# The last graph layer of a GNN kernel: scatter to both halves of the PSUM rows, and seven chunks of a round looked up on TensorE where there were six

## The chip, the cores and the metric

One NeuronCore of a Trainium2 chip runs the whole program. The metric is the device time of one execution in microseconds. All data are float32 except where bf16 is named. A node array has 6250 rows of 64 features; there are 200000 edges, sorted by their destination.

## The reference, cut to what matters

```python
def _L3_gnn_ref(x, edge_index, edge_attr, W_e, b_e, W_gin, b_gin, gamma, beta):
    e = edge_attr @ W_e + b_e
    src, dst = (edge_index[0], edge_index[1])
    msg = jax.nn.relu(x[src] + e)
    agg = jax.ops.segment_sum(msg, dst, num_segments=x.shape[0])
    h = ((1.0 + EPS_GIN) * x + agg) @ W_gin + b_gin
    mean = jnp.mean(h, axis=0)
    var = jnp.var(h, axis=0)
    h = (h - mean) * jax.lax.rsqrt(var + BN_EPS) * gamma + beta
    return jax.nn.relu(h)
...
    x = _layernorm(x + _L0_gnn_ref(...))
    x = _layernorm(x + _L1_gnn_ref(...))
    x = _layernorm(x + _L2_gnn_ref(...))
    x = _layernorm(x + _L3_gnn_ref(...))
```

Four layers run one after the other, each on the result of the one before. The change touches the last one: for each edge a row of `x` is fetched by the edge's source, the edge's own product is added, a relu taken, and the result summed by destination; the sums then go through `W_gin`.

## The kernel before, in words

**Tiling.** The edges are padded to 196 groups of 1024. A group is 8 chunks (`C`) of 128 edges, one edge to a partition. Four groups (`RING`) are a round, so a round has 32 chunks and there are 49 rounds (`ROUNDS`). The nodes lie in 49 tiles of 128 rows (`NT`).

**Two ways to fetch a source row.** Most chunks are fetched by GpSimd: one indirect DMA for each chunk of 128 rows (`gathers`, L494) into the slot `xg[:, r, c]` of the ring. The chunks named in `LOOKED` (L69) are looked up on TensorE instead, a round ahead, by the class `Lookup` (L535 on). VectorE makes from the source numbers of the looked up chunks of one round a key (`keys`, L580 to L585), and from the key for each of the 49 node tiles a one-hot matrix in bf16 (`search`, L595, 128 columns for each chunk, 768 for six). TensorE multiplies each chunk's 128x128 match with the tile's rows, which are split into three bf16 parts and so 192 columns wide (`look`, L615). The sum over the 49 tiles stands in PSUM, two chunks (a pair) to a bank, and VectorE adds the three parts into `xg` (`choose`, L634), one reduction for each pair. `LOOKED_UP` (L70) says how many of the list each layer takes: 4 in the first layer, 6 in the last. The other two layers have no lookup of this kind. The 49 tiles are cut into 8 pieces of 6, the last of 7; a step of the ring looks up two pieces, and the matches have two buffers, so that VectorE may search one piece while TensorE multiplies the other.

In the first round every chunk is gathered, 32 of them; in the 48 others 26 are (6, 6, 7 and 7 in the four groups), and the six others come from the lookup of the round before.

**One step of the ring in the last layer** (L1622 to L1704), on each engine:

- SyncE loads the indices of a group and its edge attributes, and once a round the source numbers of the chunks to be looked up (L561), spread over all partitions.
- GpSimd waits for the indices and for the slot to be free: a group's gathers may start when the group four before it has been summed (`need(pool, rows_used, ...)`). Then it issues them one after another.
- TensorE: the edge product of group n (L1649, one f32 matmul of 512 columns), the lookup's piece 2r, the scatter of group n - 1 (L1642), the lookup's piece 2r + 1. The scatter is 8 f32 matmuls, one for each chunk: the messages of 128 edges (64 columns) are the weights, the one-hot of their destinations within a window of 80 nodes streams, and all 8 add into the rows 0 to 63 of one PSUM bank.
- VectorE: the one-hot of group n (L509), the search of a piece of the next round, the search of the piece after it, at r = 3 also the keys of the round after the next; then the addition of the scatter of group n - 1 to `node_sum` at its window (L1683), the sum of edge product and fetched rows (L1701), and at r = 3 the choosing.
- ScalarE: the relu (L1664).

In the last round nothing is looked up any more (`ahead` is false). Each f32 matmul shows as two records of a load and a multiply each; a bf16 one as one.

**After the loop**: 49 f32 matmuls, one for each tile, multiply `node_sum[0:64]` with `W_gin` (L1726), and the norms follow. `Wgin` is loaded once at the start of the program, among the other weights, whose semaphore VectorE waits for at L322 with the count `S_W_ALL`. The whole of `node_sum`, 128 partitions, is set to zero when the first and the second layer have read it, and rows 0 to 63 hold the features by node; the last layer starts from the node's own features in these rows.

The core of the scatter and of what frees a slot:

```python
for c in range(C):
    last = nc.tensor.matmul(pG[0:D, 0:W], msg[:, b, c, :], hot[:, b, c, :], start=(c == 0), stop=(c == C - 1))
...
need(pool, rows_used, RING * i + r - (RING - 1))
```

Of the kernel before, what the change touches and what calls it, by code (L numbers as in the profile page):

```python
# [24 lines left out]
ALU = mybir.AluOpType  # L25
# [3 lines left out]
P = 128  # L29
W = 80  # L30
# [35 lines left out]
GPASSES_MAX = -(-(N + 1) // min(w for w, _, _ in SEGS))  # L66
FAR = 1.0e6

LOOKED = ((0, C - 1), (1, C - 1), (2, C - 1), (3, C - 1), (0, C - 2), (1, C - 2))  # L69
LOOKED_UP = (4, 0, 0, 6)  # L70


def gathered_chunks(layer, r):
# [57 lines left out]
def build_program(nc, x, src, src_looked_up, dst, edge16, edge64, We2, be2, Wm2, bm2, eps2, gamma2, beta2,  # L131
                  w_i, w_j, W_e, b_e, W_gin, b_gin, gamma3, beta3, out):
    with ExitStack() as ctx:
# [45 lines left out]
        WeBD = sb("WeBD", [P, P])  # L179
        WmBD = sb("WmBD", [P, P])  # L180
        W3BD = sb("W3BD", [P, C * D])
        Wgin = sb("Wgin", [D, D])
        be_col = sb("be_col", [P, 1])
        bm_parts = sb("bm_parts", [3, C * D], bf16)
        ones_parts = sb("ones_parts", [3, P], bf16)
# [17 lines left out]
        with ExitStack() as ps:  # L203
# [13 lines left out]
            steps = sb("steps", [1, P], f32, ps)  # L217
            s_idx, s_zero, s_w, s_iota, s_v = (sem(n, ps) for n in ("s_idx", "s_zero", "s_w", "s_iota", "s_v"))
            s_norm = sem("s_norm", ps)
            S_W_ALL = 16 * (1 + 8 + 2 + C + 2 + 4 + C)  # L220
            wsq = sb("wsq", [P, D], f32, ps)
            bm_rows = sb("bm_rows", [3, C * D], f32, ps)
            bm_rest = sb("bm_rest", [3, 2, C * D], f32, ps)
# [5 lines left out]
            with nc.Block() as block:  # L229
                @block.sync  # L230
                def _(sp):
                    sp.dma_start(dst_i[:, :], dst.rearrange("(q e) -> q e", q=Q)).then_inc(s_idx, 16)
                    sp.dma_start(src_i[:, :], src.rearrange("(q e) -> q e", q=Q)).then_inc(s_idx, 16)
                    sp.dma_start(xn[:, :, :], x.rearrange("(t p) d -> p t d", p=P)).then_inc(s_w, 16)
                    given = {"gamma2": gamma2, "beta2": beta2, "w_i": w_i, "w_j": w_j, "b_e": b_e,
                             "b_gin": b_gin, "gamma3": gamma3, "beta3": beta3}
                    for name, v in given.items():
                        sp.dma_start(vec[name][:, :], v.partition_broadcast(P)).then_inc(s_w, 16)
                    sp.dma_start(eps_col[:, :], eps2.partition_broadcast(P)).then_inc(s_w, 16)
                    sp.dma_start(Wgin[:, :], W_gin).then_inc(s_w, 16)  # L240
                    for c in range(C):
                        sp.dma_start(bm_rows[:, c * D:(c + 1) * D], bm2.partition_broadcast(3)).then_inc(s_w, 16)
                    for h in range(2):
                        sp.dma_start(be_col[h * D:(h + 1) * D, :], be2.unsqueeze(1)).then_inc(s_w, 16)
                    sp.wait_ge(s_zero, 4)
                    for h in range(2):
                        at = slice(h * D, (h + 1) * D)
                        sp.dma_start(WeBD[at, at], We2).then_inc(s_w, 16)
                        sp.dma_start(WmBD[at, at], Wm2).then_inc(s_w, 16)
                    for c in range(C):  # L250
                        sp.dma_start(W3BD[c * D3:(c + 1) * D3, c * D:(c + 1) * D], W_e).then_inc(s_w, 16)
                    sp.wait_ge(s_w, S_W_ALL)

# [1357 lines left out]
        with ExitStack() as ls:  # L1611
# [5 lines left out]
            pG = bank[1]  # L1617
            pE = [bank[2], bank[3]]
            in_window = bank[4][:, 0:W]
            lookup = Lookup(3, ls, "summed", [wide[:, 0:BANK], wide[:, BANK:2 * BANK], bank[5]])  # L1620
            with nc.Fori(0, npasses):
                with nc.Block() as block:  # L1622
                    load = edge_loads(3, idx, attr, edge16)
                    gather = gathers(3, xg, idx)

                    @block.sync
                    def _(sp):
                        lookup.load(sp, 1)
                        load(sp, S["e_product"], lambda i: lookup.load(sp, i + 2) if ahead(i) else None, peel_last=True)

                    @block.gpsimd
                    def _(pool):
                        gather(pool, S["summed"])

                    @block.tensor
                    def _(pe):
                        def scatter(n, b):
                            pe.wait_ge(S["msg_done"], n + 1)
                            pe.wait_ge(S["hot_done"], n + 1)
                            need(pe, S["added"], n)  # L1640
                            for c in range(C):
                                last = nc.tensor.matmul(pG[0:D, 0:W], msg[:, b, c, :], hot[:, b, c, :], start=(c == 0), stop=(c == C - 1))  # L1642
                            last.then_inc(S["scattered"], 1)

                        def step(i, r):
                            n, b = RING * i + r, r % 2
                            pe.wait_ge(ring_sems["attr_in"][r], 16 * (i + 1))
                            need(pe, S["summed"], n - 1)
                            nc.tensor.matmul(pE[b][:, :], attr[:, r, :], W3BD[:, :], start=True, stop=True).then_inc(S["e_product"], 1)  # L1649
                            if ahead(i):  # L1650
                                lookup.look(pe, i + 1, 2 * r)
                            if not (isinstance(n, int) and n == 0):
                                scatter(n - 1, 1 - b)
                            if ahead(i):
                                lookup.look(pe, i + 1, 2 * r + 1)
                        pe.wait_ge(S["split"], 5)
                        over_groups(pe, step, lambda: scatter(G - 1, 1), peel_last=True)

                    @block.scalar
                    def _(act):  # L1660
                        def step(i, r):
                            n, b = RING * i + r, r % 2
                            act.wait_ge(S["summed"], n + 1)
                            nc.scalar.activation(msg[:, b].rearrange("p c d -> p (c d)"), msg[:, b].rearrange("p c d -> p (c d)"),  # L1664
                                                 ACT.Relu).then_inc(S["msg_done"], 1)
                        over_groups(act, step)

                    @block.vector
                    def _(dve):
                        windows = Windows(1)  # L1670
                        show_iota(dve, in_window)
                        lookup.keys(dve, 1)
                        lookup.split_rows(dve, rows[:, 1])
                        lookup.search(dve, 1, 0)

                        def last_window(i):
                            if isinstance(i, int) and i == ROUNDS:
                                windows.load(i)
                        def add(n, r):
                            at = windows.of(r, 1)  # L1680
                            dve.wait_ge(S["scattered"], n + 1)
                            need(dve, S["added"], n)
                            nc.vector.tensor_tensor(node_sum[0:D, at], node_sum[0:D, at], pG[0:D, 0:W], ALU.add).then_inc(S["added"], 1)  # L1683

                        def step(i, r):
                            n = RING * i + r
                            need(dve, S["scattered"], n - 1)
                            one_hot(hot, i, r, in_window).then_inc(S["hot_done"], 1)
                            if ahead(i):
                                lookup.search(dve, i + 1, 2 * r + 1)  # L1690
                            if ahead(i):
                                lookup.search_next(dve, i, r)
                            if r == 0:
                                windows.load(i)
                            if not (isinstance(n, int) and n == 0):
                                add(n - 1, r)

                            dve.wait_ge(ring_sems["gathered"][r], gathered_by(3, i, r))
                            need(dve, S["chosen"], lookup.pairs * i)
                            dve.wait_ge(S["e_product"], n + 1)  # L1700
                            nc.vector.tensor_tensor(msg[:, r % 2].rearrange("p c d -> p (c d)"), pE[r % 2][:, :],  # L1701
                                                    xg[:, r].rearrange("p c d -> p (c d)"), ALU.add).then_inc(S["summed"], 1)
                            if ahead(i) and r == RING - 1:
                                lookup.choose(dve, i + 1, xg)  # L1704
                        over_groups(dve, step, lambda: add(G - 1, 0), last_window, peel_last=True)
                next_pass(3)


        with ExitStack() as ls:
# [10 lines left out]
            with nc.Block() as block:  # L1720
                @block.tensor
                def _(pe):
                    for j, t0 in enumerate(range(0, NT, 8)):
                        need(pe, s_hused, j - 1)
                        for t in range(t0, min(t0 + 8, NT)):
                            last = nc.tensor.matmul(bank[2 + j % 2][:, (t - t0) * D:(t - t0 + 1) * D], node_sum[0:D, t * P:(t + 1) * P],  # L1726
                                                    Wgin[:, :], start=True, stop=True)
                        last.then_inc(s_h, 1)
                    pe.wait_ge(s_part, 1)
# [90 lines left out]
```

## Time and profile before

| | |
|---|---|
| median of 3 runs | 6526.57 us (6526.45 to 6527.16) |
| the profiled execution's own time | 6525.8 us |
| its span in the profile | 6524.0 us |
| TensorE busy over the span | 5492.7 us, 84% |
| VectorE busy | 4353.5 us, 67% |
| ScalarE busy | 3408.6 us, 52% |
| GpSimd busy | 4135.9 us, 63% |
| the last layer's loop | about 4798 to 6440 us of the span |

Shares over the whole span mix four layers with different limits; what the change touches lies in the last quarter. The engines are PE (TensorE's multiplies), PEld (its weight loads, which run beside them), DVE (VectorE), ACT (ScalarE), POOL (GpSimd) and SP (SyncE). L615 is line 615 of the kernel. A line of a group gives its count, its busy time, the mean of one in ns, and after the bar the idle time of the engine just before it with what ended it; "issue" is idle time that ended with no other engine's event. The busy time of GpSimd counts an indirect DMA's issue, not the gap that follows it.

### The profile page before, as it was taken

The page shows a single profiled execution, that of the slowest core. Times are in us where ns is not written, and L with a number is a line of the kernel's source. Part 1 is how long each engine was busy: PE and PEld are TensorE (multiplying, and loading weights), DVE is VectorE, ACT ScalarE, POOL GpSimd, SP SyncE. Part 2 cuts the span into 40 slices and gives each one's busy share as a digit, 9 for nine tenths or more (in the row PEclk, how much of TensorE's full clock was granted, in tenths as well). Part 3 has the DMA queues.
Part 4 walks back from the last instruction along what each step waited for, and adds up shares of the span by engine and source line. Part 5 has one row for each costly group of instructions (what it writes and reads, how often), then busy time and mean ns, then how long its engine had stood idle before and what let it go on. Part 6 is the DMA issues. An engine that isn't in the chain of part 4 may idle for free. (4 is left out here: it accounts for less than half of the span.)

```text
span 6524.0 us, 160514 instructions
## 1 busy us (share of the span) xinstructions
PE 5492.7 (84%) x51847; PEld 4828.1 (74%) x51847; DVE 4353.5 (67%) x14262; ACT 3408.6 (52%) x9378; POOL 4135.9 (63%) x4341
## 2 busy tenths in 40 slices
PE   6999999999927777777777776999969999999995
PEld 5888888888727666676666663778859999899995
DVE  7666666666665555555555559998877777777776
ACT  5777777777726656656666655899920000000000
POOL 5777777777737777777777750000047777777773
PEclk8999999999956666666767668999989999999997
DMA  2222222222221111111111110000012222222221
GB/s 68 63 62 65 62 63 65 62 63 63 60 40 27 27 27 27 27 27 27 27 27 27 27 21 1 0 0 0 0 39 46 44 46 46 46 46 46 47 46 27
DMA packets 313522, 250.74 MB, mean 38 GB/s; under 512 B 181215, under 2 KB 207920, under 8 KB 313136
## 3 DMA queue, kind: packets, MB, share of 16 engines
q0 software_dynamic: 135168, 139.49, 13.2%
q1 hardware_dynamic: 178292, 110.49, 6.2%
q8 instruction: 32, 0.52, 0.0%
q14 instruction: 30, 0.25, 0.0%
HBM read 244.77 MB, written 4.86 MB: 38 GB/s over the span
## 5 line engine op out<-in xcount | busy, mean ns | idle before, releaser
L494 POOL DMA_INDIRECT xg<-table,idx x2848 | 2724.3, 957 | 975.8 <-issue 860.9
L494 POOL DMA_INDIRECT xg<-in_x,idx x1376 | 1338.0, 972 | 424.5 <-issue 417.3
L595 DVE TENSOR_SCALAR match<-tile_key 128x512 bf16<-128x512 bf16 (+1 forms) x4716 | 1298.7, 345 | 371.9 <-PE bank L615 348.9
L615 PEld LDWEIGHTS wide<-split,match 128*128 128x128 bf16 x14112 | 1159.0, 98 | 239.4 <-issue 189.6
L615 PE MATMUL wide<-split,match 128*128 128x192 bf16 x14112 | 1294.4, 247 | 0.0
L1664 ACT ACTIVATE msg<-msg 128x512 f32<-128x512 f32 x196 | 123.5, 630 | 1517.4 <-DVE msg L1701 1517.4
L615 PE MATMUL bank<-split,match 128*128 128x192 bf16 x9408 | 902.0, 246 | 0.0
L1079 PE MATMUL bank<-ident,mask 128*80 128x128 f32 x1568 | 373.9, 419 | 534.7 <-ACT mask L1152 534.7
L615 PEld LDWEIGHTS bank<-split,match 128*128 128x128 bf16 x9408 | 787.8, 98 | 0.0
L1424 ACT CAST counts<-bank 128x550 bf16<-128x550 f32 (+3 forms) x982 | 695.7, 738 | 106.6 <-PE bank L1355 99.1
L1079 PEld LDWEIGHTS bank<-ident,mask 128*80 128x80 f32 x1568 | 263.0, 181 | 597.1 <-ACT mask L1152 440.0
L509 DVE TENSOR_TENSOR hot<-bank,dst_rel 128x640 f32<-128x640 f32 x588 | 480.1, 817 | 272.0 <-PE bank L1086 262.4
L796 ACT ACTIVATE apart<-iota,src_lo 128x128 bf16<-128x128 f32 x1568 | 613.4, 391 | 0.0
L1362 PE MATMUL bank<-split,counts 128*128 128x192 bf16 x4802 | 539.6, 247 | 0.5 <-ACT counts L1424 0.5
L1533 POOL TENSOR_TENSOR node_sum<-node_sum,block_sum 64x128 f32 x98 | 49.6, 506 | 764.9 <-ACT block_sum L1407 764.9
L1143 ACT COPY kept<-xg 128x520 f32<-128x520 f32 x196 | 122.4, 625 | 760.2 <-DMA xg<-table,idx 760.2
L797 ACT ACTIVATE apart<-iota,src_hi 128x49 bf16<-128x49 f32 x1568 | 509.6, 325 | 0.0
L1355 PE MATMUL bank<-cell_hot,lo_hot 128*128 128x275 bf16 (+3 forms) x1964 | 426.7, 300 | 92.5 <-DVE cell_hot L1489 70.5
L1489 DVE TENSOR_SCALAR cell_hot<-cells,round_key 128x196 bf16<-128x196 f16 (+3 forms) x1568 | 499.1, 318 | 0.0
L1072 PEld LDWEIGHTS bank<-cols,hotT 80*128 80x128 f32 x3136 | 476.1, 239 | 3.8 <-DVE cols L1194 0.2
L1362 PEld LDWEIGHTS bank<-split,counts 128*128 128x128 bf16 x4802 | 422.7, 98 | 64.0 <-ACT counts L1424 0.7
L1072 PE MATMUL bank<-cols,hotT 80*128 80x2 f32 x3136 | 460.2, 278 | 0.0
(285 smaller groups left out, 8457.8 us busy)
## 6 DMA issues: line engine op xcount, KB each, us to landing
attr<-in_edge_attr SPq DMA_DIRECT2D x196, 256.0 KB
xg<-table,idx POOLq DMA_INDIRECT x2848
xg<-in_x,idx POOLq DMA_INDIRECT x1376
src_b<-in_src_looked_up SPq DMA_DIRECT2D x49, 384.0 KB
src_b<-in_src_looked_up SPq DMA_DIRECT2D x49, 256.0 KB
attr<-in_edge_attr SPq DMA_DIRECT2D x196, 64.0 KB
idx<-in_src SPq DMA_DIRECT2D x588, 4.0 KB
si_all<-si_row SPq DMA_DIRECT2D x1, 3136.0 KB, 11.3
```

What stands on the lines that cost most here:

```text
L494: nc.gpsimd.indirect_dma_start(xg[:, r, c, 0:D + (layer == 1)], None, table[layer][:, :], bass.IndirectOffsetOnAxis(ap=idx[:, r, c:c + 1], ...
L509: return nc.vector.tensor_tensor(hot[:, r % ring], in_window.unsqueeze(1).to_broadcast([P, C, W]), col.unsqueeze(2).to_broadcast([P, C, W] ...
L595: last = nc.vector.tensor_scalar(self.match[:, j % 2, t - PIECES[j][0], :], self.tile_key[:, :], float(t + 1), None, ALU.is_equal)
L615: last = nc.tensor.matmul(self.at[c], self.match[:, j % 2, t - PIECES[j][0], c * P:(c + 1) * P], self.split[:, t].rearrange("p k d -> p (k ...
L796: nc.scalar.activation(apart[:, c, 0:P], iota0[:, :], ACT.Abs, bias=src_lo[:, col], scale=-1.0)
L797: last = nc.scalar.activation(apart[:, c, P:P + NT], iota0[:, 0:NT], ACT.Abs, bias=src_hi[:, col], scale=-1.0)
L1072: last = nc.tensor.matmul(pL[:, 2 * c:2 * c + 2], hotT[:, b, c * P:(c + 1) * P], cols2[:, :], start=True, stop=True)
L1079: last = nc.tensor.transpose(pK[c // 4][0:W, (c % 4) * P:(c % 4 + 1) * P], mask[:, c, :], ident[:, :])
L1355: last = nc.tensor.matmul(pC[b][:, h * BANK:h * BANK + cols], lo_hot[:, b, h if UNIT[s] == 2 else 0, :], cell_hot[:, b, h * cols:(h + 1) * ...
L1362: last = nc.tensor.matmul(pB[par][:, 0:3 * D], counts[:, par, t, :], split[:, t].rearrange("p k d -> p (k d)"), start=(t == 0), stop=(t == ...
L1424: nc.scalar.copy(to, from_.rearrange("p h (y w) -> p h y w", w=w)).then_inc(g_kept, 1)
L1489: last = nc.vector.tensor_scalar(cell_hot[:, b, h * cols:(h + 1) * cols], cells[:, 0:cols], round_key[:, par, g:g + 1], None, ALU.is_equal)
```

## The change

The list of looked up chunks gets a seventh entry, the last but one chunk of the ring's third group, and the last layer takes all seven. A fourth PSUM bank (`bank[0]`, free in this layer) takes it. The even chunks of a group are scattered to the rows 0 to 63 of the PSUM bank and the odd ones to rows 64 to 127, each half with a start and a stop of its own. The addition to `node_sum` takes all 128 partitions, so that its two halves hold a part of the sum each, and the product with `W_gin` contracts over 128 rows with `W_gin` loaded twice, one above the other. The first layer still takes four chunks of the list.

```diff
-LOOKED = ((0, C - 1), (1, C - 1), (2, C - 1), (3, C - 1), (0, C - 2), (1, C - 2))
-LOOKED_UP = (4, 0, 0, 6)
+LOOKED = ((0, C - 1), (1, C - 1), (2, C - 1), (3, C - 1), (0, C - 2), (1, C - 2), (2, C - 2))
+LOOKED_UP = (4, 0, 0, 7)
...
-        Wgin = sb("Wgin", [D, D])
+        Wgin = sb("Wgin", [P, D])
...
-            S_W_ALL = 16 * (1 + 8 + 2 + C + 2 + 4 + C)
+            S_W_ALL = 16 * (1 + 8 + 1 + 2 + C + 2 + 4 + C)
...
-                    sp.dma_start(Wgin[:, :], W_gin).then_inc(s_w, 16)
+                    for h in range(2):
+                        sp.dma_start(Wgin[h * D:(h + 1) * D, :], W_gin).then_inc(s_w, 16)
...
-            lookup = Lookup(3, ls, "summed", [wide[:, 0:BANK], wide[:, BANK:2 * BANK], bank[5]])
+            lookup = Lookup(3, ls, "summed", [wide[:, 0:BANK], wide[:, BANK:2 * BANK], bank[5], bank[0]])
...
                             for c in range(C):
-                                last = nc.tensor.matmul(pG[0:D, 0:W], msg[:, b, c, :], hot[:, b, c, :], start=(c == 0), stop=(c == C - 1))
+                                at = (c % 2) * D
+                                last = nc.tensor.matmul(pG[at:at + D, 0:W], msg[:, b, c, :], hot[:, b, c, :], start=(c < 2), stop=(c >= C - 2))
...
-                            nc.vector.tensor_tensor(node_sum[0:D, at], node_sum[0:D, at], pG[0:D, 0:W], ALU.add).then_inc(S["added"], 1)
+                            nc.vector.tensor_tensor(node_sum[:, at], node_sum[:, at], pG[:, 0:W], ALU.add).then_inc(S["added"], 1)
...
-                            last = nc.tensor.matmul(bank[2 + j % 2][:, (t - t0) * D:(t - t0 + 1) * D], node_sum[0:D, t * P:(t + 1) * P],
+                            last = nc.tensor.matmul(bank[2 + j % 2][:, (t - t0) * D:(t - t0 + 1) * D], node_sum[:, t * P:(t + 1) * P],
                                                     Wgin[:, :], start=True, stop=True)
```

## Rows read from the trace of the kernel before

**Rows 1.** Windows, last loop: length, busy PE, PEld, DVE, ACT, POOL, clock, DMA share, GB/s.
```profile
4820.00:6440.00 1620.00, 1607.95 (x17640) 1446.11 (x17640) 1236.79 (x3283) 123.52 (x196) 1225.71 (x1271) 1.00 0.22 46
```

**Rows 2.** Who waited for whom, 5600 to 6200 us: total us, times, longest.
```profile
POOL xg L494 <- issue: 140.8, 462, 0.3
DVE match L595 <- PE bank L615: 130.4, 108, 2.0
...
PEld wide L615 <- issue: 39.4, 137, 0.3
```

**Rows 3.** Line L585, last layer: min/median/max ns, first and last start.
```profile
L585 DVE SCALAR_TENSOR_TENSOR tile_key<-lo_b,part,tile_b x48: 1017/1019/1021, 4851.7 to 6413.4; 128x768 bf16<-128x768 int32 x48
```

**Rows 4.** Timeline of TensorE, 5715.4 to 5725.5 us: start, us from first to last, what.
```profile
5716.73 2.48 PE L615 MATMUL wide<-split,match 128*128 128x192 bf16 x28
5719.05 1.32 PE L615 MATMUL bank<-split,match 128*128 128x192 bf16 x14
5720.21 1.05 PE L1649 MATMUL bank<-W3BD,attr 128*128 128x512 f32 x2
5721.09 2.15 PE L615 MATMUL wide<-split,match 128*128 128x192 bf16 x24
5723.07 1.16 PE L615 MATMUL bank<-split,match 128*128 128x192 bf16 x12
5724.16 1.32 PE L1642 MATMUL bank<-hot,msg 128*64 128x80 f32 x16
5725.41 0.26 PE L615 MATMUL wide<-split,match 128*128 128x192 bf16 x1
...
5724.16 1.16 PEld L1642 LDWEIGHTS bank<-hot,msg 128*64 128x64 f32 x16 [0.16 <-issue]
```

**Rows 5.** Groups by form, 5600 to 6200 us: count, busy us, mean ns, idle before.
```profile
L494 POOL DMA_INDIRECT xg<-table,idx x473 | 456.6, 965 | 144.1 <-issue 140.8 <-DVE msg L1701 3.4
...
L595 DVE TENSOR_SCALAR match<-tile_key 128x768 bf16<-128x768 bf16 x887 | 282.9, 387 | 134.5 <-PE bank L615 130.4 <-DVE tile_key L585 4.1
...
L1642 PEld LDWEIGHTS bank<-hot,msg 128*64 128x64 f32 x1161 | 84.2, 137 | 11.3 <-issue 11.3
```

**Rows 6.** Timeline of the loop's end, in the last round.
```profile
6416.74 0.67 DVE L1701 TENSOR_TENSOR msg<-bank,xg 128x512 f32<-128x512 f32 x1
...
6431.79 0.94 POOL L494 DMA_INDIRECT xg<-table,idx  x1 [0.30 <-issue]
6434.83 0.69 DVE L1701 TENSOR_TENSOR msg<-bank,xg 128x512 f32<-128x512 f32 x1 [5.06 <-DMA xg<-table,idx]
```

**Rows 7.** Groups by form, VectorE, 300 to 900 us (the first layer).
```profile
L595 DVE TENSOR_SCALAR match<-tile_key 128x512 bf16<-128x512 bf16 x823 | 190.8, 303 | 4.1 <-DVE tile_key L585 4.1
```

**Rows 8.** Timeline of TensorE's loads in the first layer, two stretches.
```profile
1001.29 1.00 PEld L615 LDWEIGHTS bank<-split,match 128*128 128x128 bf16 x12
1002.28 1.19 PEld L738 LDWEIGHTS bank<-hot,msg 128*65 128x65 f32 x16
...
1008.90 0.36 PEld L744 LDWEIGHTS wide<-key_hot 128*128 128x128 bf16 x8
1009.19 0.94 PEld L615 LDWEIGHTS wide<-split,match 128*128 128x128 bf16 x12
```

**Rows 9.** Timeline of TensorE's multiplies in the second layer.
```profile
3512.74 1.85 PE L1072 MATMUL bank<-cols,hotT 80*128 80x2 f32 x16
3514.45 0.43 PE L1092 MATMUL bank<-topD,ones 80*128 80x80 f32 x2
```

**Rows 10.** Line L1726, after the loop: min/median/max ns, first and last start.
```profile
L1726 PE MATMUL bank<-Wgin,node_sum x98: 417/418/461, 6447.0 to 6467.8; 64*128 64x64 f32 x98
```

**Rows 11.** Timeline of the program's start, SyncE's queue and VectorE.
```profile
18.52 0.53 SPq L240 DMA_DIRECT2D Wgin<-in_L_gnn_W_gin  x1
...
41.68 0.35 DVE L324 CAST bm_part<-bm_rows 3x512 bf16<-3x512 f32 x1
```

**Rows 12.** Timeline of VectorE just after the round's end of rows 4.
```profile
5721.91 1.88 DVE L595 TENSOR_SCALAR match<-tile_key 128x768 bf16<-128x768 bf16 x6
```

## The prediction

> **What bounds the kernel now.** Only the last layer's loop changes, so the first view is the busy time of its stretch alone, 4820 to 6440 us. There TensorE is busy for 1608 of 1620 us at a granted clock of 1.00, 2.4 GHz, while VectorE is busy for 1237, GpSimd for 1226 and ScalarE for 124 [rows 1]. A busy TensorE alone proves little, so the waits come next: VectorE waits 130 us in 600 for TensorE's lookups, and TensorE's queue waits for no other engine for long; what it has is "issue", 39 us in pieces of at most 0.3 [rows 2]. Nor do GpSimd's waits name anybody: 462 of them are "issue" of 0.3 us, the gap that follows every gather [rows 2]. So two engines look full, and the question is which one sets the round.
>
> A round is 4 groups of 8 chunks. The key step at L585 runs once a round, 48 times between 4851.7 and 6413.4 [rows 3]: (6413.4 - 4851.7) / 47 = 33.23 us a round. TensorE's own pieces must add up to that if it is the bound, and they do [rows 4]: 28 and 14 lookups from 5716.73 to 5720.21 are 42 in 3.48 us, 82.9 ns each, and 294 a round make 24.37; the edge product holds it from 5720.21 to 5721.09, 0.88, four times 3.52; the scatter goes from 5724.16 to 5725.41, 1.25, and the 12 lookups ahead of it take 1.09 where 12 x 0.0829 = 0.99 was due, so it costs 1.25 + 0.10 = 1.35, four times 5.40 [rows 4]. Sum 33.29 against 33.23. GpSimd needs 26 gathers of 965 ns and 144.1 / 473 = 305 ns of gap [rows 5]: 26 x 1.27 = 33.0. TensorE is the bound, GpSimd 0.2 us behind it, and neither can pay for the other: work taken from GpSimd gains at most the end of the layer, work put on TensorE is paid in full.
>
> **Part 1: the seventh chunk on TensorE.** It adds 49 lookups to each of 48 rounds, 2352 x 82.9 ns = **+195.0 us**, all on the path. In exchange one of 26 gathers goes: 48 x 1.27 = 61 us of GpSimd, which nothing in the middle of the layer waits for; cost and gain there nil. At the end it counts. The last sum (6434.83) waited 5.06 us for its gathers, the last of them issued at 6431.79 [rows 6]. With 4 us to spare each round GpSimd will be as far ahead as the ring allows: the last group's seven gathers may then start when the group four before it has been summed (6416.74 + 0.67 = 6417.4), end 7 x 1.27 = 8.9 later at 6426.3, and land the 2.1 us later that the rows show, 6428.4, before the sum's own turn at 6434.83 - 5.06 = 6429.8. So the wait goes: **-5.1 us**. Next late is then TensorE's and VectorE's own last round.
>
> VectorE's part grows too. A match of 768 costs 387 ns and one of 512 costs 303 [rows 5, 7], so 128 more cost 42 ns, 49 x 42 = 2.1 us a round; the keys and the choosing, at their share, add some 0.6. VectorE goes from 1237 / 1620 = 76% to about 81% of a longer round [rows 1]. Hidden, if it keeps its lead where a round ends, which is a rival below. The longer index load goes on a queue that nobody waits for. The fourth pair's bank was free in this layer.
>
> **Part 2: the scatter to two halves.** The same 16 load-and-multiply pairs (8 chunks, two passes each), but odd chunks go to columns 64 to 127 of the array. What it saves is the open number, since no matmul of the trace writes at row 64 of PSUM. Now the loads follow each other at (1.16 - 0.137) / 15 = 68 ns, a single load being 137 [rows 4, 5], so the stream is 16 x 68 = 1.09 of the 1.35 us. The rest, 0.26, is the switch into and out of a 64-column tile: the scatter of the first layer, 65 columns wide, starts its loads right as the last lookup's load ends (1001.29 + 1.00), and the 64-column one comes after 0.16 us of nothing [rows 4, 8]. That stays.
>
> The bounds of the saving. Upper end, the halves overlap fully: both passes of a chunk go to the same half, so each chunk can overlap its second pass with the next one's first, 9 steps in place of 16, 9 x 68 = 0.61 us; the issue allows it, as eight pairs of 49 columns went by from 1008.90 to 1009.19, 36 ns each [rows 8]. It saves 0.48. Middle, the multiplies overlap but the f32 loads come one after another: 16 pairs with 128-column f32 weights and only 2 moving columns took 3512.74 to 3514.45, 107 ns each [rows 9], half of it for 64 columns, 53; 16 x 53 = 0.85, saving 0.24. Lower end: nothing, 0; and below nothing, if the loads stop hiding. I take the mean of the first two, 0.36 us, since loads and multiplies of one half both hide today but two passes in a row still share a half. Over the 4 x 48 = 192 groups of the bound stretch: **-69 us**.
>
> On that number the Trainium skill, "TensorEngine Tiling (Array Packing)", section "Key Properties", says that different tiles can execute their loads and matmuls in parallel, and its overview gives up to 2x for a dimension of 64 or less. Half of the whole 1.35 us would be 192 x 0.67 = 129 us, an estimate by that page, and the time 6587; no row here shows two tiles at once.
>
> **Parts of no cost.** The product after the loop has the same 98 records, at most 461 ns each [rows 10]; with 128 in place of 64 rows they have as many columns to load and to stream. The add to the sums takes 128 in place of 64 partitions of the same 80 columns. The second load of the weights is one more DMA of 0.53 us at 18.52, over 20 us ahead of VectorE's first use of that group of loads at 41.68 [rows 11].
>
> **Sum.** +195.0 - 69 - 5.1 = +120.9 us. The profiled execution took 6525.8 us, the median of the runs is 6526.6, 0.8 more: 6525.8 + 120.9 + 0.8 = **6647.5 us**, slower by 1.9%. A round would be 33.23 + 4.06 - 1.44 = 35.85 us.
>
> **Rivals.**
> 1. *Full overlap*, 0.48 saved: 192 x 0.48 = 92, +98, **6624**, and 6608 if a third of the 0.26 us of switching went too. For it: issue at 36 ns. Against it: passes of a chunk in one half, and f32 loads at 53 ns. Chance 0.25.
> 2. *No overlap*, because the array takes the pairs in turn whatever half they name (the change not doing what it says): 195 - 5.1 = +189.9, **6717**. For it: no row shows an overlap of matmuls. Chance 0.21.
> 3. *Loads no longer hidden* when the half changes: each pair takes 53 + 68 = 121 ns, the stream 1.94, and 192 x 0.85 = 163 are added: **6880**. Against it: loads in the same rows and columns hide today. Chance 0.05. The Trainium skill, "TensorE: Matmul & The Clock Gate", section "The mechanism", speaks for it: a load overlaps a running matmul only where its row group differs, and here no row group does. This trace disagrees with that rule already, at 68 ns a pair.
> 4. *VectorE is late where a round ends.* The second search of a new round is done at 5721.91 + 1.88 = 5723.79 and its lookup starts at 5725.41, 1.62 us later [rows 4, 12]. VectorE gets some 1.4 us more in the stretch before it (19 matches at 42 ns and the 0.6 of keys and choosing), TensorE 19 lookups more and two shorter scatters, +0.85; the margin stays at about 1.1. If it were gone by 1 us each round, +48: **6695**. Chance 0.04.
> 5. *GpSimd set the round all along* (the faster side). Then the round becomes 25 x 1.27 = 31.75, and 48 x 1.48 = 71 us go: **6456**. For it: 33.0 is close to 33.23, and the last sum waited for a gather. It decides only if TensorE too gets under 31.75, which wants 33.23 + 4.06 - 31.75 = 5.54 us a round off four scatters that cost 5.40 in all. Chance 0.02.
>
> **How the numbers follow.** My forecast has 0.42, the rivals 0.57, and 0.01 is left for within 0.2%, which is about what a measurement of this kernel can tell from no change. Slower: 0.42 + 0.25 + 0.21 + 0.05 + 0.04 = 0.97. The forecast's own range is 6624 to 6670. The 8-in-10 range must take in rival 2 (6717 and a few us for the spacing of a lookup), rival 4 and rival 1 to its lower end: 6608 to 6722. It leaves out rivals 3 and 5.
>
> **What would show it.** Right: rounds of 35 to 36.5 us between the key steps; 9408 + 2352 lookups into banks other than the wide one, still 82 to 83 ns apart; TensorE without waits; the scatter's 16 records in less than 1.25 us, about 0.9; GpSimd now idle some 4 us a round, released by the sum at L1701; no wait for gathers at the last sum. Wrong: TensorE waiting for a match or a sum, a scatter of 0.5 us or of 2, a lower granted clock, or a round below 33.2, which no account of TensorE's pieces here allows.

## The result, and the profile after

The changed kernel takes 6607.56 us (median of 4 runs, 6605.23 to 6608.01) against 6526.86 us: 1.0123 times as long, with a 95% interval of 1.0108 to 1.0138. It is slower, as forecast, but by 81 us and not by 121, and the time lies 0.4 us under the lower end of the range. In the profiled executions the span went from 6524.0 to 6605.9 us, 81.9 more.

First the windows of the loop and of 600 us in its middle, with the columns of [rows 1]:

```profile
4820.00:6520.00 1700.00, 1692.78 (x19976) 1531.06 (x19976) 1321.98 (x3330) 122.85 (x195) 1226.63 (x1224) 1.00 0.20 44
5600.00:6200.00 600.00, 600.00 (x7107) 544.09 (x7105) 466.35 (x1182) 42.83 (x68) 428.37 (x427) 1.00 0.20 44
```

TensorE is busy throughout at a granted clock of 1.00, as in [rows 1]. Its queue again waits for nobody for long, and GpSimd now has waits of its own: 16.3 us for the sum, and "issue" of up to 2.0 us where it was 0.3 (who waited for whom, 5600 to 6200 us, beside [rows 2]):

```profile
POOL xg L495 <- issue: 155.5, 404, 2.0
DVE match L596 <- PE bank L616: 126.4, 103, 2.4
PEld wide L616 <- issue: 37.8, 132, 0.3
POOL xg L495 <- DVE msg L1703: 16.3, 23, 1.0
```

The key step runs once a round, as in [rows 3] (the view of its line):

```profile
L586 DVE SCALAR_TENSOR_TENSOR tile_key<-lo_b,part,tile_b x48: 1150/1152/1153, 4855.7 to 6504.9; 128x896 bf16<-128x896 int32 x48
```

(6504.9 - 4855.7) / 47 = 35.09 us a round, where it was 33.23. What a group costs TensorE is in its timeline, beside [rows 4]:

```profile
5716.35 2.15 PE L616 MATMUL wide<-split,match 128*128 128x192 bf16 x24
...
5718.34 1.65 PE L616 MATMUL bank<-split,match 128*128 128x192 bf16 x18
...
5719.83 1.05 PE L1651 MATMUL bank<-W3BD,attr 128*128 128x512 f32 x2
...
5722.69 1.65 PE L616 MATMUL bank<-split,match 128*128 128x192 bf16 x18
...
5724.27 0.61 PEld L1644 LDWEIGHTS bank<-hot,msg 128*64 128x64 f32 x16 [0.16 <-issue]
5724.27 0.77 PE L1644 MATMUL bank<-hot,msg 128*64 128x80 f32 x16
...
5724.98 0.26 PE L616 MATMUL wide<-split,match 128*128 128x192 bf16 x1
```

The 42 lookups from 5716.35 to 5719.83 are 82.9 ns each, unchanged. The scatter is what moved: 5724.27 to 5724.98 is 0.71 us, and the 18 lookups ahead of it take 1.58 where 18 x 0.0829 = 1.49 was due, so it costs 0.80 us against 1.35 (that is also the median of 148 scatters between 5000 and 6300 us). The 16 loads, 136 ns each, follow each other at (0.61 - 0.136) / 15 = 32 ns on average; before it was 68. One by one they start in pairs, 7 ns apart within a pair and 69 ns from pair to pair, as two halves do that each keep the old pace. So 4 x (1.35 - 0.80) = 2.2 us a round are saved and 4.06 added: 33.23 + 4.06 - 2.2 = 35.09, the measured round.

The gathers and the search, in the groups by form (beside [rows 5]):

```profile
L495 POOL DMA_INDIRECT xg<-table,idx x427 | 428.8, 1004 | 171.9 <-issue 155.5 <-DVE msg L1703 16.3
L596 DVE TENSOR_SCALAR match<-tile_key 128x896 bf16<-128x896 bf16 x842 | 288.7, 410 | 130.2 <-PE bank L616 126.4 <-DVE tile_key L586 3.9
```

A gather takes 1004 ns where it took 965. And the end of the layer, the timeline beside [rows 6]; the last sum now waits 1.26 us for its rows, not 5.06:

```profile
6508.51 0.68 DVE L1703 TENSOR_TENSOR msg<-bank,xg 128x512 f32<-128x512 f32 x1
...
6517.45 0.94 POOL L495 DMA_INDIRECT xg<-table,idx  x1 [0.30 <-issue]
...
6520.62 0.69 DVE L1703 TENSOR_TENSOR msg<-bank,xg 128x512 f32<-128x512 f32 x1 [1.26 <-DMA xg<-table,idx]
...
6522.03 1.34 PE L1644 MATMUL bank<-hot,msg 128*64 128x80 f32 x16 [3.05 <-ACT msg L1666]
6528.94 1.32 PE L1728 MATMUL bank<-Wgin,node_sum 128*128 128x64 f32 x5 [5.57 <-PEq L447]
```

The last scatter of the kernel before, and the windows at the end of both layers, before and after:

```profile
6436.23 2.40 PE L1642 MATMUL bank<-hot,msg 128*64 128x80 f32 x16 [6.83 <-ACT msg L1664]
```

```profile
6435.00:6447.00 12.00, 2.40 (x16) 2.15 (x16) 1.53 (x6) 0.63 (x1) 0.00 (x0) 0.50 0.00 0
6520.00:6530.00 10.00, 2.40 (x21) 2.17 (x22) 1.71 (x6) 0.63 (x1) 0.00 (x0) 0.55 0.01 3
```

The 81.9 us in order of time: up to the first key step +4.0 (4851.7 to 4855.7, of which 1.2 came in before the layer's loop); 47 rounds at +1.86, **+87.4**; from the last key step to the last sum 15.7 us in place of 21.4, **-5.7**; from there to the product with `W_gin` (6528.9, before 6447.0) 8.3 in place of 12.2, **-3.9**; and from there to the end 77.0 both times.

### The profile page after: what moved, and what is told of

Its sections match the earlier page's. It is cut to its first block and busy times, and to the rows that moved or that the text cites. A ratio compares the mean times of both kernels' runs of the same rounds, so it can differ in the third digit from the quotient of the medians.

```text
span 6605.9 us, 165313 instructions
## 1 busy us (share of the span) xinstructions
PE 5565.7 (84%) x54199; PEld 4900.5 (74%) x54199; DVE 4439.5 (67%) x14310; ACT 3409.6 (52%) x9378; POOL 4134.6 (63%) x4293
## 5 line engine op out<-in xcount | busy, mean ns | idle before, releaser
L596 DVE TENSOR_SCALAR match<-tile_key 128x512 bf16<-128x512 bf16 (+1 forms) x4716 | 1356.5, 357 | 378.4 <-PE bank L616 355.8
L616 PE MATMUL bank<-split,match 128*128 128x192 bf16 x11760 | 1096.0, 246 | 0.0
L616 PEld LDWEIGHTS bank<-split,match 128*128 128x128 bf16 x11760 | 982.3, 98 | 0.0
```

The costliest lines, as they stand in the source:

```text
L596: last = nc.vector.tensor_scalar(self.match[:, j % 2, t - PIECES[j][0], :], self.tile_key[:, :], float(t + 1), None, ALU.is_equal)
L616: last = nc.tensor.matmul(self.at[c], self.match[:, j % 2, t - PIECES[j][0], c * P:(c + 1) * P], self.split[:, t].rearrange("p k d -> p (k ...
```

## The experiments

Each kernel was timed beside the kernel before on the same chip. Chips differ by up to 20 us in the kernel before (6524.1 to 6543.7), so across calls the ratios compare, not the times.

**e1: the halves alone.** The list and its banks go back to six chunks.

```diff
-LOOKED_UP = (4, 0, 0, 7)
+LOOKED_UP = (4, 0, 0, 6)
```

> The halves alone, six chunks looked up as before. Theory A (two chains end together: TensorE's at 33.23 us a round, and GpSimd's 1280 gathers at 1.273 us, which never wait for anybody): the scatter falls from 1.35 to 0.80 us, TensorE would come down to 33.23 - 4 x 0.55 = 31.0 us a round, but the round goes only to GpSimd's 33.0, TensorE begins to wait for sums, and the last gather starts where it did, near 6431 us of the span: 6522 to 6527 us, at most a few us faster, what comes after the last gather included. Rival (GpSimd has slack of its own, its pace follows the ring's): the round follows TensorE, 47 x 2.2 = 103 us less, about 6425 us.

6520.4 us against 6524.1, ratio 0.9995 (0.9986 to 1.0004): no difference that can be measured. The scatter costs 0.80 us as in the changed kernel, yet the round is (6396.0 - 4852.1) / 47 = 32.85 us, not 31.0. The key step and the gathers of the whole layer:

```profile
L586 DVE SCALAR_TENSOR_TENSOR tile_key<-lo_b,part,tile_b x48: 1017/1019/1021, 4852.1 to 6396.0; 128x768 bf16<-128x768 int32 x48
L495 POOL DMA_INDIRECT xg<-table,idx x1280: 940/947/4112, 4804.0 to 6429.6; - x183
```

Who waited for whom, 5600 to 6200 us, names the bound:

```profile
POOL xg L495 <- issue: 144.8, 475, 0.3
DVE msg L1703 <- DMA xg<-table,idx: 74.8, 73, 2.3
DVE match L596 <- PE bank L616: 57.0, 36, 1.8
PEld wide L616 <- DVE xg L635: 46.1, 18, 2.9
```

Each sum now waits for its gathers (73 waits, one a group), the choosing behind it is late, and TensorE waits for that. Theory A holds: two chains end together in the kernel before, and shortening TensorE's gives nothing. The rounds are 0.38 us shorter, 18 us in all, but the last gather starts at 6429.6 us where it was 6431.8, and the last sum waits for it in both kernels. A kernel with fewer gathers and the scatter as before was not run.

**e2: the seventh chunk alone.** The scatter stays on rows 0 to 63.

```diff
-                                at = (c % 2) * D
-                                last = nc.tensor.matmul(pG[at:at + D, 0:W], msg[:, b, c, :], hot[:, b, c, :], start=(c < 2), stop=(c >= C - 2))
+                                last = nc.tensor.matmul(pG[0:D, 0:W], msg[:, b, c, :], hot[:, b, c, :], start=(c == 0), stop=(c == C - 1))
```

> The seventh chunk alone, all eight chunks of a group scattered to rows 0 to 63 as before. Theory A (lookups are paid in full on TensorE): a round of 33.23 + 49 x 0.0829 = 37.3 us, 47 x 4.06 = 191 us more, less 5 to 10 at the layer's end: 6707 to 6717 us, the scatter at 1.35 us as before. Rival (some of the lookups' price in the changed kernel is hidden, and the halves brought less than 0.55 us a group): below 6690 us.

6712.3 us against 6524.1, ratio 1.0287 (1.0271 to 1.0302), +188 us; the prediction's sum without any overlap was +189.9.

```profile
L585 DVE SCALAR_TENSOR_TENSOR tile_key<-lo_b,part,tile_b x48: 1150/1151/1153, 4856.7 to 6608.9; 128x896 bf16<-128x896 int32 x48
```

The round is (6608.9 - 4856.7) / 47 = 37.28 us. The lookups are paid in full. Against the changed kernel (1.0123) the halves give back 0.0164 x 6527 = 107 us, 192 groups at 0.56.

**e4: 25 gathers.** As e1, and the chunk that the seventh lookup would take is not gathered either after the first round, so the kernel leaves out that chunk's rows and sums old ones in their place; it is run for its time alone.

```diff
-    return C - sum(1 for at, _ in LOOKED[:LOOKED_UP[layer]] if at == r)
+    return C - sum(1 for at, _ in LOOKED[:LOOKED_UP[layer]] if at == r) - (1 if layer == 3 and r == 2 else 0)
```

> The halves with six chunks looked up, and the chunk (2, C - 2) neither looked up nor gathered after the first round: 25 gathers a round, and the sum takes the first round's rows for that chunk. It shows what a seventh chunk would bring if it cost TensorE nothing. Theory A: GpSimd 25 x 1.27 = 31.75 us, TensorE 31.0, so GpSimd sets the round: 48 x 1.27 = 61 us less than the halves alone, about 6463 us. Rival (GpSimd is not what sets the round of the halves alone): no change against the halves alone, or a round of 31.0 and 6430 us.

6457.7 us, ratio 0.9898 (0.9883 to 0.9913), a round of (6336.5 - 4850.6) / 47 = 31.61 us. Its key steps:

```profile
L586 DVE SCALAR_TENSOR_TENSOR tile_key<-lo_b,part,tile_b x48: 1017/1019/1020, 4850.6 to 6336.5; 128x768 bf16<-128x768 int32 x48
```

So with the halves a seventh chunk that cost TensorE nothing would be worth 1.0%, and the bound of e1 is GpSimd's chain.

**e3: four chunks in a row on one half.**

```diff
-                            for c in range(C):
+                            for c in (0, 2, 4, 6, 1, 3, 5, 7):
```

> The changed kernel with the chunks of a scatter in the order 0, 2, 4, 6, 1, 3, 5, 7: the same 16 pairs of records and the same two halves, but four chunks in a row name one half. Theory A (what is saved is the overlap of neighbours that name different halves): the records follow each other at 68 ns again but for one change of half, the scatter costs 1.25 to 1.35 us, a round 37.1 to 37.3, 6700 to 6715 us. Rival 1 (each half has a queue of its own, and order does not matter): 0.80 us and 6607 us. Rival 2 (only the two f32 passes of one chunk got closer, not the neighbours): also 6607 us; the distance of the records in the timeline tells these two apart from theory A.

6666.9 us, ratio 1.0219 (1.0204 to 1.0235): between theory A (6700 us, 1.0265, and up) and both rivals (1.0123). Timeline of the scatter:

```profile
5717.03 1.10 PE L1644 MATMUL bank<-hot,msg 128*64 128x80 f32 x16
5718.06 2.15 PE L616 MATMUL wide<-split,match 128*128 128x192 bf16 x24
...
5717.03 0.94 PEld L1644 LDWEIGHTS bank<-hot,msg 128*64 128x64 f32 x16 [0.16 <-issue]
```

In steps of 68 ns the 16 loads take (0.94 - 0.137) / 0.068 + 1 = 12.8; before it was 16, in the changed kernel 8. So the order matters, and the saving is the overlap of two halves, as theory A says; both rivals fall. But a strict order of starts would give 15 steps, with one overlap where the half changes. Three of the pairs overlapped there. Theory A was wrong in this, and theory B came of it: records are handed to the array some three or four ahead, and each half works off its own. The trace shows it record by record. The 16 multiplies of such a scatter split into two chains of eight, 69 ns from start to start in each. Each chain opens with a record of 283 ns where the others take 232, and the second opens 6 ns after the fifth record of the first, while three of the first have still to start; all 189 scatters between 4840 and 6560 us whose 16 multiplies the trace holds have their long records at these places. The records do not name their half: the split rests on the 69 ns.

**e5: two chunks in a row on one half.**

```diff
-                            for c in range(C):
+                            for c in (0, 2, 1, 3, 4, 6, 5, 7):
```

> The changed kernel with the chunks of a scatter in the order 0, 2, 1, 3, 4, 6, 5, 7: two chunks, so four records, name one half before the other half's turn. Theory B (from the run of 4 and 4, where three pairs still overlapped: the records are handed to the array ahead, some three or four deep, and each half then works off its own at 70 ns): runs of four records are hardly longer than that depth, the 16 records take 8 to 11 steps of 70 ns, the scatter costs 0.80 to 1.0 us, 6607 to 6645 us. Rival (records start strictly in order, and only a direct neighbour in the other half can run beside one): three changes of half overlap one step each, 13 steps of 70 ns, 0.35 us more a group than the changed kernel, about 6675 us.

6617.3 us, ratio 1.0138 (1.0123 to 1.0154), 0.0015 or 10 us above the changed kernel.

```profile
5723.97 0.66 PEld L1644 LDWEIGHTS bank<-hot,msg 128*64 128x64 f32 x16 [0.16 <-issue]
```

(0.66 - 0.137) / 0.068 + 1 = 8.7 steps, where a strict order would need 13. Theory B's forecast holds. Record by record, the fifth opens the second chain 13 ns after the first record, and the thirteenth 13 ns after the ninth; in e3 it is the ninth, 6 ns after the fifth. In all three places the other half starts once the record four places ahead of its own has started. That is a reading of start times; how the hardware hands the records over is not seen in a trace.

**e6: the scatter at 65 columns, seven chunks.** As e2, with a column of zeros added to each message; the sum and the relu write 64 of the 65 columns.

```diff
-            msg = sb("msg3", [P, 2, C, D], f32, ls)
+            msg = sb("msg3", [P, 2, C, D + 1], f32, ls)
...
-                                last = nc.tensor.matmul(pG[0:D, 0:W], msg[:, b, c, :], hot[:, b, c, :], start=(c == 0), stop=(c == C - 1))
+                                last = nc.tensor.matmul(pG[0:D + 1, 0:W], msg[:, b, c, :], hot[:, b, c, :], start=(c == 0), stop=(c == C - 1))
```

> The seventh chunk alone (as e2), with the messages 65 columns wide, a column of zeros added, so that the scatter no longer runs on a 64-column tile; what else it adds is the strided write of the sum and the relu. Theory C (0.2 to 0.26 us of each scatter is the switch into the 64-column tile and back, and it stands in the halves' scatter as well): no 0.16 us ahead of the scatter's first load, the scatter costs 1.10 to 1.15 us in place of 1.35, 192 x 0.2 to 0.25 = 38 to 48 us less than the seventh chunk alone, about 6670 us. Rival (the 0.16 us is the queue's own wait for the semaphores ahead of the scatter, whatever the tile): no change, 6712 us.

6667.2 us, ratio 1.0215 (1.0199 to 1.0230) against e2's 1.0287: 0.0072 x 6526 = 47 us less, with one column more. Timelines of e6's loads and multiplies:

```profile
5721.85 1.50 PEld L615 LDWEIGHTS bank<-split,match 128*128 128x128 bf16 x18
5723.33 1.19 PEld L1646 LDWEIGHTS bank<-hot,msg 128*65 128x65 f32 x16
...
5723.41 1.27 PE L1646 MATMUL bank<-hot,msg 128*65 128x80 f32 x16
5724.52 1.65 PE L615 MATMUL wide<-split,match 128*128 128x192 bf16 x18
```

The gap of 0.16 us ahead of the first load is gone (5721.85 + 1.50 = 5723.35), and the scatter costs 1.11 us in place of 1.35. The medians of 139 scatters of e2 and 143 of e6 say the same, 1.346 and 1.106 us. Theory C holds: 0.24 us of every 64-column scatter goes with the change from 128-column matmuls to 64-column ones and back, and the halves pay it too: 0.80 = 0.55 of stream and 0.25 of change.

**v1: the seventh chunk in every third round.** Alone, neither part helps; a mix should balance the chains. The loop's body becomes three rounds; `seventh(i)` is true in every third.

```diff
+    one(0)
+    with eng.Fori(0, ROUNDS // 3 - 1) as j:
+        for k in (1, 2, 3):
+            one(Round(j, k))
...
+                    if self.extra and p == 2 and seventh(i):
+                        chunks.insert(0, 6)
...
-                        over_groups(pe, step, lambda: scatter(G - 1, 1), peel_last=True)
+                        over_thirds(pe, step, lambda: scatter(G - 1, 1))
```

> The halves, six chunks looked up, and the seventh in every third round alone, 16 of 48. Theory A (the two chains bound the layer together): TensorE (2 x 31.0 + 35.1) / 3 = 32.4 us a round, GpSimd (2 x 33.0 + 31.75) / 3 = 32.6 us, so GpSimd sets it still and its 16 gathers less are worth 16 x 1.27 = 20 us: 6500 to 6506 us. Rival (the ring is too short to even out rounds of different length, and each round takes the longer of its two chains: 33.0, 33.0, 35.1): 33.7 us a round, 48 x 0.5 = 24 us slower than the kernel before, 6550 us.

6565.0 us, ratio 1.0058 (1.0044 to 1.0072), slower, which neither had foreseen at that size. The timeline shows where a body ends, and the waits of the whole layer how often:

```profile
5670.23 1.32 PE L680 MATMUL bank<-split,match 128*128 128x192 bf16 x14
5675.08 1.12 PE L1717 MATMUL bank<-W3BD,attr 128*128 128x512 f32 x2 [3.53 <-issue]
```

```profile
PE bank L1717 <- issue: 49.2, 14, 3.9
```

At each of the 14 ends of the long body TensorE stands for 3.5 us with nothing to wait for; the body of one round has no such gap in [rows 4] or after. Behind the gap shown the next 24 lookups take 3.79 us in place of 2.15, at a granted clock of 0.53 (5676.0 to 5679.6 us). Whether the length of the body or the reckoning of its semaphore counts makes the gap was not tested apart.

**v2: the same, written out.** The 49 rounds stand one after another, without a loop.

```diff
-    one(0)
-    with eng.Fori(0, ROUNDS // 3 - 1) as j:
-        for k in (1, 2, 3):
-            one(Round(j, k))
-    for i in range(3 * (ROUNDS // 3 - 1) + 1, ROUNDS):
+    for i in range(ROUNDS):
         one(i)
```

> As v1, the seventh chunk in every third round, but the 49 rounds of the last layer written out one after another instead of a loop whose body is three rounds. Theory D (v1 lost its gain at the 14 ends of its long body, where TensorE's queue stood for 3.5 us each, 49 us in all, and the balance of the two chains itself is sound): no such gaps, rounds of 32.6 us on average, 6500 to 6508 us. Rival (rounds of different length can't be evened out by the ring, as v1's rival): rounds near 33.7 us, 6545 us or more.

6522.9 us against 6528.2, ratio 0.9991 (0.9982 to 1.0000). The gaps at the body's ends are gone and 44 us with them, (1.0058 - 0.9991) x 6527, so theory D is right on those. But the gain is 5 us where 20 were due.

**v3: the halves with six, written out.** v2 with `LOOKED_UP = (4, 0, 0, 6)` and without the skipped gather.

> The halves with six chunks looked up in every round (as e1), the 49 rounds written out. It tells how much of v2 is the writing out. Theory D: GpSimd's 1280 gathers set the end as in e1, the form of the loop changes nothing: within 3 us of e1, 6520 to 6525 us. Rival (the loop itself costs something each round that the writing out saves, or the longer program costs loads of instructions): more than 5 us away from e1.

6527.5 us against 6528.2, ratio 0.9996 (0.9987 to 1.0005): the same as e1's 0.9995. The form of the loop is worth nothing, and v2's mix 0.0005, 3 us, which is inside the uncertainty. So none of the versions up to here that gather or look up every chunk beats the kernel before by more than its measurement can tell; v2 stands at the edge. The groups by form, v2 first, show where v2's gain went:

```profile
L550 POOL DMA_INDIRECT xg<-table,idx x469 | 458.0, 977 | 142.9 <-issue 140.2 <-DVE msg L1765 2.7
```

```profile
L550 POOL DMA_INDIRECT xg<-table,idx x474 | 457.3, 965 | 144.4 <-issue 143.5 <-DVE msg L1765 0.9
```

12 ns more for each of 1264 gathers are 15 us, three quarters of the 20. The changed kernel has the same, 1004 ns for 965. So the last two kernels ask what slows a gather.

**e7: a wider search that nobody uses.** Six chunks looked up and 26 gathered, but keys and matches for seven.

```diff
                 self.count, self.reader = LOOKED_UP[layer], reader
+                self.edges = RE = self.count * P
+                self.count = min(self.count, 6)
                 self.pairs = -(-self.count // 2)
-                self.edges = RE = self.count * P
```

> The halves with six chunks looked up and 26 gathered (as e1), but VectorE searches 896 columns as with seven chunks, the last 128 of them used by nobody, and loads and keys are 896 wide too. Theory E (a gather takes longer while VectorE searches, and the wider search is why gathers went from 965 ns to 1004 in the changed kernel): the mean gather here 985 to 1005 ns, a round 26 x 0.02 to 0.04 = 0.5 to 1.0 us longer, 6545 to 6570 us. Rival (gathers are slower in the changed kernel for another reason, and in e1's setting VectorE has room to spare): 962 ns as in e1, 6520 us.

**e8: only the load and the keys wide.** As e7, with the search back at 768 columns.

```diff
-                    last = nc.vector.tensor_scalar(self.match[:, j % 2, t - PIECES[j][0], :], self.tile_key[:, :], float(t + 1), None, ALU.is_equal)
+                    last = nc.vector.tensor_scalar(self.match[:, j % 2, t - PIECES[j][0], 0:self.count * P], self.tile_key[:, 0:self.count * P], float(t + 1), None, ALU.is_equal)
```

> As e7, but the search is 768 columns wide again; only the load of the source numbers and the three key steps ahead of the search stay at 896 columns. Theory E (it is the search): gathers at 962 to 967 ns, 6520 to 6526 us. Rival (the longer index load, 448 KB in place of 384, or the keys slow the gathers): 985 ns or more, and a time near e7's.

Both on one chip, where the kernel before took 6543.7 us: e7 6568.3, ratio 1.0037 (1.0023 to 1.0051); e8 6535.4, ratio 0.9987 (0.9978 to 0.9997). The gathers of e7, then of e8:

```profile
L495 POOL DMA_INDIRECT xg<-table,idx x464 | 459.6, 991 | 141.5 <-issue 141.5
```

```profile
L495 POOL DMA_INDIRECT xg<-table,idx x472 | 456.3, 967 | 143.9 <-issue 143.9
```

24 ns x 1280 gathers = 31 us, and the two kernels are 33 us apart. Only the search's width differs between them, so theory E holds. Gather by gather, 5000 to 6380 us, the traces show the same inside one kernel: gathers beside which no search ran against gathers with a search beside them for at least nine tenths of their length, medians in ns.

| kernel, width of the search | no search beside | within searches |
|---|---|---|
| before, 768 | 944 | 953 |
| e8, 768 | 947 | 956 |
| e7, 896 | 944 | 1017 |
| changed kernel, 896 | 944 | 1017 |
| e2, 896 | 944 | 1022 |

The mean at 896 columns still differs from kernel to kernel, 987 ns in e2, 991 in e7, 1004 in the changed kernel and 1019 in e3; what makes that difference stays open. The Trainium skill, "DMA: Bandwidth & Descriptors", section "SWDGE vs HWDGE vs iDMA", says that GpSimd writes the descriptors of such a DMA into a part of SBUF from which a VectorE instruction in a mode with two ports locks it out. If the bf16 search is such an instruction, the trace agrees in the direction, and shows the size but not the mechanism, nor why 768 columns cost 9 ns and 896 cost 73.

e8 is 0.0013 below the kernel before, and its interval just leaves out 1. It does the work of e1 and carries unused keys on top, and e1's interval on another chip (0.9986 to 1.0004) takes in 1, so this is not counted as a gain.

## Why the prediction was right or wrong, point by point

- **The bound.** Right for the round. TensorE's pieces sum to it before (33.29 for 33.23) and after (343 lookups 28.43, edge products 3.56, scatters 3.20: 35.19 for 35.09), and e2 paid the lookups in full: 37.28 us a round where the account gives 33.23 + 4.06 = 37.29. That GpSimd's chain stands right behind is e1's null result and e4's 1.0%. But the sentence "TensorE is the bound" does not hold for the layer's end: the last sum of the kernel before waited for GpSimd, and e1 took 18 us off the rounds and nothing that can be measured off the time.
- **Part 1, +195 us.** Right: 82.9 ns a lookup in both kernels. The tail, -5.1, measured -5.7, but in part by luck: the wait did not go, it fell to 1.26 us. Without it the last sum would have come 10.85 us after the sum four groups before (6520.62 - 1.26 - 6508.51), where it was 13.03 before: four shorter scatters, 2.2 us, which the tail's account left out. VectorE's part was mis-sized: 128 more columns cost 410 - 387 = 23 ns a match and not 42. Its "81%" does not follow from its own terms either, which give (25.4 + 2.7) / 35.85 = 78%; measured, 1321.98 / 1700 = 78%.
- **Part 2, the step that failed.** The term "0.36 us saved a group, -69 us" was mis-sized; it measures 0.55 us a group, 192 x 0.55 = 106 us. That is 37 of the 40 us between forecast and result; with it the sum gives 6611 us. Two of its reasons fell. The first was "both passes of a chunk go to the same half", hence "9 steps in place of 16": the run takes 8, and e3 and e5 show that a half's records need not stand next to the other half's to overlap. The second was "the f32 loads come one after another", at 53 ns: loads for the two halves start 7 ns apart and came every 32 ns on average, so the price of the second layer's 128-column loads says nothing about loads that go to different halves. With both gone the bound of 0.48 was no bound; the true one was half the stream, 1.09 / 2 = 0.55.
- **The switch of 0.26 us that stays.** Right: 0.24 by e6, and the halves' scatter pays 0.25. It was read from two rows of the trace of before alone.
- **The rivals.** Rival 1 (full overlap, 6624) came nearest, with 0.25; its lower end, 6608, leaned on a smaller switch for the wrong reason. Beside the forecast stood the Trainium skill, "TensorEngine Tiling (Array Packing)", section "Key Properties": loads and matmuls of different tiles in parallel. The trace agrees for the stream, which halved; the whole scatter did not halve, since the switch stayed at 0.25 us. Rivals 2 and 3 fell with 32 ns a load. The Trainium skill's rule beside rival 3, that a load overlaps a running matmul only where its row group differs ("TensorE: Matmul & The Clock Gate", section "The mechanism"), does not agree with these loads, all of the same 128 rows and 7 ns apart. Rival 4 didn't come: TensorE's waits name no match. Rival 5 fell: TensorE set the round, and e1 and e4 show that GpSimd does so only where TensorE's own is shorter.
- **The signs.** The round (35.09 in 35 to 36.5), the spacing of the lookups and TensorE without waits came as written; the scatter's 16 records, 0.71 us, were shorter than "about 0.9", and the last sum still waits. "9408 + 2352 lookups into banks other than the wide one" was misread: 9408 is the wide one's own count in both traces, and the others went from 4704 to 7056.
- **What wasn't foreseen.** The gathers' 1004 ns: GpSimd's idle time was given as some 4 us a round, and 35.09 - 25 x 1.31 = 2.3 is left; 1.0 of the difference is the slower gathers, the rest the shorter round. It costs nothing here and took three quarters of v2's gain. The 3.9 us after the last sum: 1.1 of them are the last scatter, 1.34 us where it took 2.40. It ran at a granted clock of 0.50 in both kernels (6436.2 to 6438.7 and 6522.0 to 6523.4 us), after TensorE had stood idle for 6.83 and 3.05 us, so the difference is the overlap of the halves again, at the lower clock. The other 2.8 us are a shorter wait of VectorE for TensorE's queue at the end of the block; why it is shorter stays open.

## What to carry to other kernels

Where two engines fill the same round, price a shift of work between them by what the receiving one pays in full, and look for the mix at which both end together before moving a whole unit; here the unit (4.06 us of TensorE for 1.27 of GpSimd) was larger than the slack. The f32 matmuls here, 64 weight columns and 80 moving ones that add into one result, run two at a time when they go to the two halves of the PSUM rows and the sum is taken later, here at no cost that shows in the next contraction over 128 rows (421 ns a record, 418 before). Of such a packing only the stream halves, not the change into 64 columns and back. And before a body of a loop is made longer, look at what happens at its end.

## What the runs showed of the hardware that was not expected

- f32 matmuls of 64 weight columns and 80 moving ones, 69 ns from start to start on one half of the array, start in pairs 7 ns apart when the chunks alternate between the halves. Two chunks in a row on a half cost almost nothing (8.7 steps of 68 ns in place of 8), four in a row 12.8, and there the second half starts its first record while three earlier ones of the first half have still to start.
- The change from 128-column matmuls to 64-column ones and back costs 0.24 us; 65 columns were faster than 64 (1.11 us against 1.35 for the same scatter).
- A search of 896 bf16 columns in place of 768 on VectorE made GpSimd's indirect DMAs 24 ns longer on average (967 to 991): 944 to 947 ns with no search beside them, 956 within searches of 768 and 1017 within searches of 896.
- A loop body of three rounds cost TensorE 3.5 us at each of its ends and, at the one looked at, 1.6 us more at a granted clock of 0.53; a body of one round showed no gap.
